# Token and mixing stages of a fused transformer kernel, unrolled in groups of four samples with the engines on different groups; expert weight split moved from the convolution stage to the routing stage

**Trace summary.** The page is one execution under the profiler, slowest core; times in us unless marked ns, Lnnn a source line. Parts: engine busy times, 40 slices in busy tenths (PEclk is TensorE's granted clock), DMA queues, the critical chain, the costliest instruction groups (busy, mean ns, idle before and its releaser), DMA issues.

```text
span 7335.1 us, 119453 instructions
## 1 busy us (share of the span) xinstructions
PE 6210.0 (85%) x26443; PEld 3698.4 (50%) x26443; DVE 5262.1 (72%) x19353; ACT 4308.1 (59%) x9562; POOL 2807.5 (38%) x4080
## 2 busy tenths in 40 slices
PE   5225597094999999999999999999999999999996
PEld 4215354062555555555555555555555555555554
DVE  3362254474888888888888788888887888878884
ACT  2121243053676667676777667666766676767774
POOL 2124301643343434343434444443434343434343
PEclk8556799596999999999999999999999999999997
DMA  4527343344222222222222222222222222222222
GB/s 145 143 58 265 88 133 101 67 102 117 54 63 60 70 54 63 60 59 64 60 63 59 70 60 63 59 70 53 69 53 72 53 69 54 59 64 66 57 59 75
DMA packets 460476, 563.59 MB, mean 77 GB/s; under 512 B 186323, under 2 KB 416632, under 8 KB 457459
## 3 DMA queue, kind: packets, MB, share of 16 engines
q1 hardware_dynamic: 397011, 455.12, 23.1%
q0 software_dynamic: 62752, 100.66, 5.4%
HBM read 348.01 MB, written 80.41 MB: 58 GB/s over the span
## 4 chain that ended last, share of the span: by engine, by line
PE 54%; DVE 11%; issue 7%; ACT 4%; DMA 1%; DVEq 0%; SPq 0%; ACTq 0%; POOL 0%
PE mem_ps_kv L2162 35%; PE mem_ps_z L2151 9%; DVE mem_wt L2471 5%; PE mem_ps_c L2237 3%; ACT mem_ex L2303 2%; PE mem_ps_c L2222 1%; PE mem_ps_c L2229 1%; DVE mem_mx L2527 1%; PE mem_ps_s L2212 1%; DVE mem_ps_s L2522 1%; PE mem_ps_s L2229 1%; PE mem_ps_s L2222 1%; DVE mem_ps_c L2522 1%; PE mem_ps_a L2182 1%; DVE mem_match L2615 1%
## 5 line engine op out<-in xcount | busy, mean ns | idle before, releaser
L2162 PE MATMUL mem_ps_kv<-mem_wt,mem_table 128*128 128x488 f32 x8064 | 4061.2, 585 | 212.6 <-DVE mem_wt L2471 198.2
L2303 ACT ACTIVATE mem_ex<-mem_ps_z,mem_lift 128x488 f32<-128x488 f32 x4032 | 2669.4, 665 | 919.7 <-PE mem_ps_z L2151 840.6
L2471 DVE SCALAR_TENSOR_TENSOR mem_wt<-mem_ps_z,mem_ex 128x488 f32<-128x488 f32 x4032 | 2652.0, 659 | 640.3 <-ACT mem_ex L2303 580.1
L2151 PE MATMUL mem_ps_z<-mem_Zc,mem_pick 128*128 128x488 f32 x4034 | 2731.1, 677 | 35.5 <-DVE mem_kvT L2675 17.6
L2162 PEld LDWEIGHTS mem_ps_kv<-mem_wt,mem_table 128*128 128x128 f32 x8064 | 1449.2, 190 | 1227.7 <-DVE mem_wt L2471 838.7
L2731 POOL DMA_INDIRECT mem_fetch<-lone_rows,mem_ids x1362 | 1342.5, 986 | 491.7 <-issue 418.5
L2151 PEld LDWEIGHTS mem_ps_z<-mem_Zc,mem_pick 128*128 128x128 f32 x4034 | 768.5, 191 | 672.9 <-issue 672.9
L2692 POOL TENSOR_TENSOR mem_cand<-mem_lists 122x64 f32<-122x64 f32 x635 | 131.9, 240 | 1714.9 <-DVEq L2414 1714.9
L2349 ACT ACTIVATE mem_fetch<-mem_fetch,mem_share 104x128 f32<-104x128 f32 x1376 | 543.1, 396 | 0.0
L2707 POOL TENSOR_TENSOR mem_S<-mem_S,mem_cut 122x256 f32<-122x256 f32 x127 | 78.0, 614 | 792.9 <-DVEq L2446 792.9
L2237 PEld LDWEIGHTS mem_ps_c<-mem_vv,mem_PT 91*91 91x91 f32 x3132 | 301.4, 164 | 125.7 <-issue 125.7
(11 more groups left out here) (369 smaller groups left out, 8476.3 us busy)
## 6 DMA issues: line engine op xcount, KB each, us to landing
mem_xc<-x3T_halves SPq DMA_DIRECT2D x522, 136.5 KB
mem_Zc<-mem_Zh SPq DMA_DIRECT2D x508, 122.0 KB
mem_Zc<-mem_Zl SPq DMA_DIRECT2D x508, 122.0 KB
mem_xb<-x3T_halves SPq DMA_DIRECT2D x252, 122.0 KB
moe_w<-w SPq DMA_DIRECT2D x42, 704.0 KB
mem_fetch<-lone_rows,mem_ids POOLq DMA_INDIRECT x1362
tok_patches<-in_patches SPq DMA_DIRECT2D x32, 588.0 KB, 6.1
route_raw<-in_tableT SPq DMA_DIRECT2D x8, 2048.0 KB
```

The source lines that it names most:

```text
L2151: mm(ps_z[(b * NT4 + n) % RING][:, 0:BLK], pick[:, n % NT8], Zc[:, b % 2, n // NT8], start=True, stop=True).then_inc(z_done, 1)
L2162: last = mm(ps_kv[b % 2][:, 0:BLK], table[:, n], wt[:, (b * NT4 + n) % RING], start=n == 0, stop=n == NT4 - 1)
L2303: run(ex[:, k], ps_z[k][:, 0:BLK], ACT.Exp, bias=lift[:, 0:1]).then_inc(ex_ready, 1)
L2471: stt(wt[:, k], ps_z[k][:, 0:BLK], 0.0, ex[:, k], ALU.is_ge, ALU.mult).then_inc(wt_ready, 1)
```

**Starting point.**

| | us |
|---|---|
| median of 3 runs (lowest, highest) | 7332.34 (7330.69, 7332.38) |
| profiled execution: its time, its span | 7336.71, 7335.1 |
| start of the convolution stage's first load in the trace | 217.05 |
| start of the mixing stage's first load | 298.35 |
| start of the routing stage's first load | 554.91 |
| start of the expert stage's first load | 814.78 |
| busy over the whole span: TensorE, VectorE, ScalarE, GpSimd | 6210.0, 5262.1, 4308.1, 2807.5 |

**Computes.**

```python
patches = x.reshape(32, 3, 14, 16, 14, 16)...reshape(32, 196, 768)
h  = concat([einsum('bnk,ek->bne', patches, W) + b, txt], 1)      # (32, 273, 64)
xn = layernorm(h)
# state-space layer: a kernel K(64 channels, 273 lags), then
h1 = causal_convolution(xn, K)                # by FFT in the reference
y1 = gelu(h1 + D * xn)
y2 = gelu(y1 @ W_fc.T + b_fc) + xn
h  = h + layernorm(y2) * ln_g + ln_b
x1 = layernorm(h)
# mixture of experts: 2 of 8 experts for each token
logits = x1 @ router_w.T
# ... h1 = x1 w1, h3 = x1 w3, silu(h1) * h3, w2, then attention and a product-key memory
```

**Patch.** Token stage: the loop is unrolled, and an engine's list for step g holds work of three groups: TensorE embeds group g+1, transposes the rows of group g and the normed rows of group g-1. Patches have 8 buffers instead of 4, text 12, the outputs two groups each; stores go out once for a group (four samples in one transfer) instead of once for a sample. The computation of K is spread over the first steps: its first product stands behind the embedding of group 0, its middle part on VectorE ahead of the norm of group 1.

Convolution stage: the load, split and store of the expert weights is gone. Routing stage: it stands there behind the eight tables, in four quarters with two buffers, and the stage waits for its stores.

Mixing stage: unrolled likewise. In step g VectorE does the first sum of group g+1, the bias of group g, the scaling and residual of group g-1, the sum and statistics of group g, and the final scaling of group g-1. Four-sample operations replace single-sample ones in several places; transfers are per group.

```diff
 # stage_tokens, TensorE
-            pe.wait_ge(made, 1)
-            ... kernel sums, wait for the spectrum, kernel product ...
-            pe.wait_ge(kernel_done, 1)
-            with pe.Fori(0, NB // W) as i:
-                for j in range(W): ... embed sample i*W+j
-                for j in range(W): ... transpose h of it
-                for j in range(W): ... transpose xn of it
+            for g in range(-1, NG + 1):
+                for j in range(W):
+                    if g + 1 < NG:
+                        embed((g + 1) * W + j)
+                if g == -1:
+                    pe.wait_ge(made, 1)
+                    kernel_sum(0)
+                    kernel_sum(1)
+                if 0 <= g < NG:
+                    for j in range(W):
+                        turn_h(g * W + j)
+                if g == 0:
+                    pe.wait_ge(sums_taken, 1)
+                    kernel_sum(2)
+                if g >= 1:
+                    for j in range(W):
+                        turn_x((g - 1) * W + j)
+                if g == 1:
+                    pe.wait_ge(spectrum, 1)
...
 # stage_tokens, VectorE
+            for g in range(NG):
+                if g == 0:
+                    take(0)
+                    take(1)
+                if g == 1:
+                    take(2)
...
+                    v.sem_inc(spectrum, 1)
+                if g == 2:
+                    v.wait_ge(turned, 1)
...
+                v.wait_ge(h_ready, (g + 1) * W)
+                norm.vector_var_joint(rows, h[:, g % 2])
+                if g >= 2:
+                    v.wait_ge(xn_out[g % 2], g // 2 * 16)
+                    v.wait_ge(x_turned, (g - 1) * W)
+                norm.vector_scale_joint(rows, h[:, g % 2], xn[:, g % 2], g * W)
+                v.sem_inc(normed, 1)
 # stage_conv, VectorE (and its loads and stores on the queue)
-            for j in range(2):
-                v.wait_ge(w_in[j], 16)
-                nc.vector.tensor_copy(high[:, pairs(j)], w13[:, pairs(j)]).then_inc(high_ready, 1)
-                v.wait_ge(high_ready, j + 1)
-                nc.vector.tensor_tensor(low[:, pairs(j)], w13[:, pairs(j)], high[:, pairs(j)].bitcast(F32), ALU.subtract)\
-                    .then_inc(low_ready, 1)
 # stage_mix, VectorE
-            with v.Fori(0, NB // W) as i:
...
+            for g in range(-1, NG + 1):
+                if inside(g + 1):
+                    skip(g + 1)
+                if inside(g):
+                    bias(g)
+                if inside(g - 1):
+                    residual(g - 1)
+                if inside(g):
+                    collect(g)
+                if inside(g - 1):
+                    scale(g - 1)
 # stage_mix, ScalarE
+            for g in range(-1, NG + 2):
+                if inside(g + 1):
+                    act.wait_ge(u_ready, g + 2)
+                    act.wait_ge(fc_done, (g + 1) * W)
+                    run(y1[:], u[:], ACT.Gelu).then_inc(y1_ready, 1)
+                if inside(g):
+                    act.wait_ge(t_ready, (g + 1) * W)
+                    act.wait_ge(y_done, g)
+                    run(g_[:], t[:], ACT.Gelu).then_inc(g_ready, 1)
+                if inside(g - 2):
+                    copies(g - 2)
+                if inside(g - 1):
+                    outer.scalar_joint(act, (g - 1) * W)
+                if inside(g):
+                    inner.scalar_joint(act, g * W)
 # stage_route, queue and VectorE, both behind the eight tables
+            for q in range(E // 2):
+                if q >= 2:
+                    sp.wait_ge(split_out[q % 2], 64)
+                sp.dma_start(w13[:, q % 2], d["w13_raw"][:, q]).then_inc(w_in[q % 2], 16)
+                if q >= 1:
+                    split_store(q - 1)
+            split_store(E // 2 - 1)
...
+            for q in range(E // 2):
+                v.wait_ge(w_in[q % 2], q // 2 * 16 + 16)
+                if q >= 2:
+                    v.wait_ge(split_out[q % 2], 64)
+                nc.vector.tensor_copy(high[:, q % 2], w13[:, q % 2]).then_inc(high_ready, 1)
+                v.wait_ge(high_ready, q + 1)
+                tt(low[:, q % 2], w13[:, q % 2], high[:, q % 2].bitcast(F32), ALU.subtract).then_inc(low_ready, 1)
```

More of the change, by code:

```diff
@@ L181, in stage_tokens @@
     with Mem(nc, "tok") as m:
-        xp = m.sb("patches", [128, W, KT, NIMG])
-        hT = m.sb("hT", [C, W, TOK])
+        NG, XD, TD = NB // W, 8, 12
+        xp = m.sb("patches", [128, XD, KT, NIMG])
+        hT = m.sb("hT", [C, TD, TOK])
         w = m.sb("w", [128, KT, C])
@@ L186, in stage_tokens @@
         ident = m.sb("ident", [128, 128])
[L187 to L194, removed]
+        h = m.sb("h", [CP, 2, W, CH, C])
+        xn = m.sb("xn", [CP, 2, W, CH, C])
+        xT = m.sb("xT", [C, 2, W, TOK])
+        ps_e = [m.ps(f"ps_e{j}", [C, 512]) for j in range(2)]
+        ps_t = [m.ps(f"ps_t{j}", [CP, 512]) for j in range(2)]
+        ps_x = [m.ps(f"ps_x{j}", [C, 512]) for j in range(2)]
+        ps_k = [m.ps(f"ps_k{j}", [CP, 512]) for j in range(2)]
         held = m.sem("held")
         weights_in = m.sem("weights_in")
[L197 to L208, removed]
+        pixels_in = [m.sem(f"pixels_in{j}") for j in range(XD)]
+        text_in = [m.sem(f"text_in{j}") for j in range(TD)]
+        embedded, hT_ready, h_turned, h_ready, normed, x_turned, xT_ready, dve = (m.sem(n) for n in (
+            "embedded", "hT_ready", "h_turned", "h_ready", "normed", "x_turned", "xT_ready", "dve"))
+        h_out, xn_out, xT_out = ([m.pool_dma_sem(f"tok_{n}_out{j}") for j in range(2)] for n in ("h", "xn", "xT"))
         norm = Norm(nc, m, held, depth=W)
@@ L225, in stage_tokens, with load @@
         kr = m.sb("kr", [C, TOK + CP])
[L226 to L229, removed]
+        ssm_in, sums, sums_taken, turned, kernel_done, kernel_out, kernel_dve, made, spectrum = (m.sem(n) for n in (
+            "ssm_in", "sums", "sums_taken", "turned", "kernel_done", "kernel_out", "kernel_dve", "made", "spectrum"))
         block = m.block()
+        four = lambda g: slice(g * W, (g + 1) * W)
         @block.sync
         def _(sp):
-            for t, n in ((par, "par"), (cq, "cq"), (tanr, "tanr"), (tanc, "tanc"), (dft, "dft")):
-                sp.dma_start(t[:], d[n]).then_inc(ssm_in, 16)
+            def load(s):
+                if s >= XD:
+                    sp.wait_ge(embedded, s - XD + 1)
+                sp.dma_start(xp[:, s % XD], d["patches"][s]).then_inc(pixels_in[s % XD], 16)
+                if s >= TD:
+                    sp.wait_ge(h_turned, s - TD + 1)
+                sp.dma_start(hT[:, s % TD, NIMG:TOK], d["txtT"][s]).then_inc(text_in[s % TD], 16)
             sp.dma_start(w[:], d["tokW"]).then_inc(weights_in, 16)
             sp.dma_start(b[:], d["tokb"]).then_inc(weights_in, 16)
+            load(0)
+            for t, n in ((par, "par"), (cq, "cq"), (tanr, "tanr"), (tanc, "tanc")):
+                sp.dma_start(t[:], d[n]).then_inc(ssm_in, 16)
             sp.dma_start(ident[:], d["ident"]).then_inc(weights_in, 16)
[L241 to L247, removed]
+            for s in range(1, W):
+                load(s)
+            sp.dma_start(dft[:], d["dft"]).then_inc(ssm_in, 16)
+            for s in range(W, NB):
+                load(s)
             sp.wait_ge(kernel_done, 1)
@@ new lines, in embed, with turn_h @@
+            def embed(s):
+                pe.wait_ge(pixels_in[s % XD], s // XD * 16 + 16)
+                if s >= 2:
+                    pe.wait_ge(hT_ready, s - 1)
+                for k in range(KT):
+                    last = nc.tensor.matmul(ps_e[s % 2][:, 0:NIMG], w[:, k, :], xp[:, s % XD, k, :],
+                                            start=k == 0, stop=k == KT - 1)
+                last.then_inc(embedded, 1)
+            def turn_h(s):
+                pe.wait_ge(hT_ready, s + 1)
+                pe.wait_ge(text_in[s % TD], s // TD * 16 + 16)
+                if s >= 2:
+                    pe.wait_ge(h_ready, s - 1)
+                for c in range(CH):
+                    last = nc.tensor.transpose(ps_t[s % 2][:, c * C:(c + 1) * C], hT[:, s % TD, c * CP:(c + 1) * CP],
+                                               ident[0:C, 0:C])
+                last.then_inc(h_turned, 1)
@@ new lines, in turn_x, with kernel_sum @@
+            def turn_x(s):
+                pe.wait_ge(normed, s // W + 1)
+                if s >= 2:
+                    pe.wait_ge(xT_ready, s - 1)
+                for c in range(CH):
+                    last = nc.tensor.transpose(ps_x[s % 2][:, c * CP:(c + 1) * CP], xn[:, s // W % 2, s % W, c, :],
+                                               ident[0:CP, 0:CP])
+                last.then_inc(x_turned, 1)
+            def kernel_sum(c):
+                nc.tensor.matmul(ps_k[c % 2][:, 0:4 * (C + 1)], V[:, c * CP:(c + 1) * CP],
+                                 R[:].rearrange("p a b c -> p (a b c)"), start=True, stop=True).then_inc(sums, 1)
@@ new lines, in _ @@
```

(241 more changed lines are left out.)

227 lines of the change are left out of this document (49 added, 178 removed).

**After the run.** Faster: a run takes 2.8% less time than it did.

The changed kernel takes 7129.82 us (median of 4 runs, 7123.14 to 7131.70), the kernel before 7331.81 us in the same runs: a ratio of 0.9722, 95% interval 0.9707 to 0.9737.

| stage | before, us | after, us | difference | forecast |
|---|---|---|---|---|
| tokens (from the start of the span) | 217.05 | 142.83 | -74.2 | -66 |
| convolution | 81.30 | 53.63 | -27.7 | -22 |
| mixing | 256.56 | 172.10 | -84.5 | -71 |
| routing | 259.87 | 262.62 | +2.8 | +2 |
| experts to the end (not touched) | 6520.32 | 6496.62 | -23.7 | 0 |

The account below looks back on a forecast made before the run. The prediction took nothing as saturated: a pass waits for itself. Tokens -66, mixing -71, convolution -22 and routing +2 summed to -157 us, so 7175 us, with 7135 to 7220 as the range.

Parts of the forecast that it names:

- A step as long as the busiest engine's work in a pass: Token and mixing stages: steps of about 12.5 us instead of 20.7 and 19.5 instead of 29.91, eight times each.
- Fill, drain and the kernel K in the token stage: Token stage: K's hidden part was counted against the pipeline's fill and drain, leaving a saving of 66 us.
- Fill and drain in the mixing stage: Mixing stage: about 12 us for fill and drain, taken off a saving of 83 us, leaving 71.
- The convolution stage: Removing the split's 36 us of transfers saves 22 us, as the matmuls and the stage's own stores remain.
- The routing stage: The split's 36 us fit under the scatter, whose transfers are at 8%; 2 us added for disturbance.
- The rest of the kernel: Stages behind routing, from the experts to the end: no term in the sum, forecast difference 0.
- The strongest way to no gain: Waits between neighbouring groups keep passes at 20.7 and 29.9 us, scatter slows by a quarter, convolution's 22 us lost: about 7335 us.

**Why the prediction was right in its mechanism and too small in its sum.**

**The main cause.** The passes of the token and the mixing stage waited for themselves, and the change lets the engines work on different groups at once. Tokens: a pass of 20.7 us became a step of 12.47 us. Mixing: 29.91 us became 19.00 us. With the mixing stage's engines put in series again, and all its wide operations kept, the step went back to 28.46 us and the stage from 172.10 to 239.85 us. The token stage was not put back in series: that the overlap shortened its step, and not the wider stores, is read from the trace alone, in which TensorE is busy 94% of a step. The new token stage alone took 72.9 us off its stage, the new mixing stage alone 83.9 us, moving the split alone 27.3 us off the convolution. In the traces, tokens, mixing and convolution together bring 186.4 of the 207.3 us, the routing stage gives 2.8 back, and 23.7 come from stages that were not touched.

**A step as long as the busiest engine's work in a pass: right.** From busy shares of the kernel before, the forecast was 12.5 us for tokens (TensorE, 12.2 us of work) and 19.5 us for mixing (VectorE, 18.6 us). Measured: 12.47 and 19.00 us. That the token figure is so close is in part luck: in three steps past the work on K TensorE was busy 11.8 us a step (35.25 of 37.42 us) and idle for 0.7, less work and more waiting than the 12.2 and 0.3 us of the forecast. Its granted clock was 0.91 there, against 0.71 in the window that the forecast was read from. In the mixing stage VectorE's work came to 17.5 us a step (52.38 of 57.00 us in three steps).

**Fill, drain and the kernel K in the token stage: mis-sized.** They were counted as cancelling, so the stage would gain 66 us; it gained 74.2. The first embedding starts at 7.76 us instead of 34.87, because K no longer stands ahead of it (27.1 us). From the first to the last embedding's start it took 102.2 us instead of 144.3 (42.1); seven steps of 12.47 are 87.3. The other 14.9 us come from the two steps with work on K, of 19.87 and 21.08 us, where TensorE waits for VectorE's part of K, 7.64 and 3.42 us, and multiplies for it. From the last embedding's start to the next stage it is 32.9 instead of 37.9 us (5.0).

**Fill and drain in the mixing stage: mis-sized.** 12 us were set aside. Eight steps gain 8 x 10.91 = 87.3 us and the stage gained 84.5, so they cost 2.8 us: the loop of before also had a first load and a last store that nothing covered, and the stage lasted 17.3 us beyond its eight passes before, 20.1 us beyond its eight steps after.

**The convolution stage: mis-sized.** 22 us were counted, of 36 us of transfers. The matmuls last 29.4 us before and after; the end behind them went from 32.6 to 5.0 us. All that the split held up came off, 27.6 us.

**The routing stage: right for the full change.** The split was forecast to fit beside the scatter, with 2 us of disturbance; the stage grew by 2.8 us, and by 5.6 us in the kernel that had only the split moved.

**The rest of the kernel: the step that failed.** The sum let every stage behind routing keep its time. The memory stage's stretch of weighted products fell from 5439.9 to 5415.9 us, with the same instructions. That is one execution of each kernel; the medians of the runs, less the 183.6 us of the first four stages, leave 18 us for the rest, with an interval of 9 to 31. With this term at zero the time would have been inside the range, near 7150 us; the three mis-sized terms above, 27 us in all, would not have carried it out either without this one. In eight kernels that share this stage's code the stretch took 5413 to 5440 us, and the difference goes half to TensorE's waits for weights from VectorE (198.2 us at one end, 184.7 at the other) and half to its time at the lower clock level (20.1 and 6.8 us). Why the full change shortens the stretch was not settled. Two kernels with nothing of the change, only 60 fills of an unused tile on VectorE ahead of the stage, had 5434.1 and 5430.2 us; each is one execution, and the times of one kernel spread over 11.7 us in 19 executions, so it is not shown that the fills moved it. Idle time of VectorE without a cause in the trace is 15.0 us in this stretch before and 8.6 us after, and may be a part of it.

**The strongest way to no gain** was that waits between neighbouring groups hold the old pace. In the mixing stage VectorE's idle time between two steps is 0.22 us; nothing of that sort came up. Nor did the scatter slow by a quarter: from its first to its last transfer it took 199.2 us instead of 196.3.

**What to carry to other kernels.**

Where a pass is longer than the work of its busiest engine, that engine's busy share in a window, times the pass, forecast the step of a software pipeline well in these two stages: 12.5 against 12.47 us, 19.5 against 19.00. Size the fringes (first load, last store, a serial computation ahead of the loop) from the timeline rather than by letting them cancel: here they were worth 8, 9 and 6 us. And give the range room for a long stage that is not touched: its length differed by up to 27 us in 5440 between the traces of kernels that differ only ahead of it.

**What the runs showed of the hardware.**

Scatter transfers of GpSimd, 0.93 us each in the routing stage after, were stretched while VectorE cast and subtracted the expert weights in SBUF. From the timeline of GpSimd and of VectorE, the kernel after:

```profile
536.78 1.47 POOL L1065 DMA_INDIRECT xs<-route_rows,route_pos  x1 [0.30 <-issue]
538.55 2.04 POOL L1065 DMA_INDIRECT xs<-route_rows,route_pos  x1 [0.30 <-issue]
540.90 0.93 POOL L1065 DMA_INDIRECT xs<-route_rows,route_pos  x1 [0.30 <-issue]
```

```profile
537.25 0.89 DVE L1054 CAST route_high<-route_w 128x1408 fp32r<-128x1408 f32 x1
...
538.17 1.62 DVE L1056 TENSOR_TENSOR route_low<-route_w,route_high 128x1408 fp32r<-128x1408 f32 x1
```

The transfer that began inside the subtraction (538.17 to 539.79 us) ended 0.80 us after it, about one ordinary transfer later. The Trainium skill, "SBUF — State Buffer", section "Who interferes with whom", says that VectorE and GpSimd contend for one port pair, as an exclusive lock. The trace agrees in kind: seven stretched transfers, at most 1.1 us each. It shows the other direction too: in the memory stage of the kernel before, a negation of 91x3 elements on VectorE, 0.16 us at the least, took 1.02 us while a GpSimd operation of 1.74 us ran, and it ended 0.03 us after that operation:

```profile
4252.34 1.74 POOL L2719 TENSOR_TENSOR mem_match<-mem_match,mem_rows_l 104x800 f32<-104x800 f32 x1
...
4253.09 1.02 DVE L2527 TENSOR_SCALAR mem_mx<-mem_mx 91x3 f32<-91x3 f32 x1
```

In that stage's stretch of weighted products, before and after, each of the 28 negations that took over 0.6 us ended 0.02 to 0.03 us behind a GpSimd operation. Behind the stall shown TensorE waited 1.93 us for VectorE, to 4256.05 us: the reduction next in VectorE's list started 0.34 us after the negation, and the weights that TensorE waited for came behind the reduction. So such a collision is one of the sources of TensorE's waits there. The trace of the kernel after has it too, with 0.92 us for the negation and a wait of 1.60 us, so it explains little of the difference between the two kernels.
